# The score mask of the last layer's narrow heads, moved from TensorE's banks to a VectorE add-and-maximum

## The edit

Only the last layer's calls, which pass a row mask, are touched. The mask matmul into the score banks is gone; for each bank VectorE issues two instructions of 128 x 256 that add the mask to the scores, write the sums to a tile of SBUF that nothing reads, and keep the row maximum. As this maximum is not negated, two of the four splitting steps multiply by -1. The waits for the four banks' maxima now stand together ahead of the query-key matmuls.

```diff
+    masked = c.roped[:, :, :].rearrange("p j (t k) -> p (j t) k", k=S)
...
-                    else:
-                        pe.matmul(scores[u][:, :], c.ident_bf[:, :],
-                                  row_mask[:, b * QT:(b + 1) * QT, :].rearrange("p t k -> p (t k)"), start=True, stop=False)
                 for t in range(QT):
                     for u in range(per):
                         mm = pe.matmul(scores[u][:, t * S:(t + 1) * S],
                                        c.qparts[rows(u), g, (b * QT + t) * P:(b * QT + t + 1) * P],
-                                       c.kparts[rows(u), g, b * S:(b + 1) * S], start=False, stop=(t == QT - 1 or row_mask is None),
-                                       skip_group_check=row_mask is None)
+                                       c.kparts[rows(u), g, b * S:(b + 1) * S],
+                                       start=(t == 0 and row_mask is not None), stop=True, skip_group_check=True)
...
-                    dve.tensor_reduce(c.nm[:, i % 2, u, :], scores[u][:, :].rearrange("p (t k) -> p t k", t=QT),
-                                      AX.X, ALU.max, negate=True).then_inc(maxed, 1)
+                    if row_mask is None:
+                        dve.tensor_reduce(c.nm[:, i % 2, u, :], scores[u][:, :].rearrange("p (t k) -> p t k", t=QT),
+                                          AX.X, ALU.max, negate=True).then_inc(maxed, 1)
+                    else:
+                        for t in range(QT):
+                            best = dve.tensor_tensor_reduce(masked[:, u * QT + t, :], scores[u][:, t * S:(t + 1) * S],
+                                                            row_mask[:, i // GN * QT + t, :], 1.0, LOWEST, ALU.add, ALU.max,
+                                                            c.nm[:, i % 2, u, t:t + 1])
+                        best.then_inc(maxed, 1)
...
-                v.link(dve.tensor_copy(high, nm))
-                v.link(dve.tensor_tensor(c.nm_rest[:, :, :], nm, high, ALU.subtract))
+                if row_mask is None:
+                    v.link(dve.tensor_copy(high, nm))
+                    v.link(dve.tensor_tensor(c.nm_rest[:, :, :], nm, high, ALU.subtract))
+                else:
+                    v.link(dve.tensor_scalar(high, nm, -1.0, None, ALU.mult))
+                    v.link(dve.scalar_tensor_tensor(out=c.nm_rest[:, :, :], in0=nm, scalar=-1.0, in1=high, op0=ALU.mult,
+                                                    op1=ALU.subtract))
```

## What the kernel has to compute

```python
q = _split_heads(query @ Wq.T + bq)      # [4, 16, 256, 8]
k = _split_heads(key @ Wk.T + bk)
v = _split_heads(key @ Wv.T + bv)
scores = jnp.einsum('bhqd,bhkd->bhqk', q, k) / jnp.sqrt(jnp.float32(DK))
scores = jnp.where(attn_mask == 0, jnp.float32(-60000.0), scores)
weights = jax.nn.softmax(scores, axis=-1)
out = jnp.einsum('bhqk,bhkd->bhqd', weights, v)
```

## The kernel as it stood

| what | us |
|---|---|
| median of 3 runs (lowest to highest) | 1367.29 (1366.02 to 1367.43) |
| the profiled execution, its own time | 1366.68 |
| its span in the trace | 1364.8 |
| TensorE matmul busy | 1206.1 (88%) |
| VectorE busy | 882.2 (65%) |
| ScalarE busy | 699.4 (51%) |
| row maxima of the narrow heads (L961), both layers | 79.5 (128 of 683 ns) |

### One profiled run, no edit

The page is one execution under the profiler, slowest core; times in us unless marked ns, Lnnn a source line. Parts: engine busy times, 40 slices in busy tenths (PEclk is TensorE's granted clock), DMA queues, the critical chain, the costliest instruction groups (busy, mean ns, idle before and its releaser), DMA issues. The chain is left out here.

```text
span 1364.8 us, 23803 instructions
## 1 busy us (share of the span) xinstructions
PE 1206.1 (88%) x8298; PEld 790.5 (58%) x8314; DVE 882.2 (65%) x2703; ACT 699.4 (51%) x1937; POOL 300.3 (22%) x600
## 2 busy tenths in 40 slices
PE   1888788989999989989989989989999878897895
PEld 0354566755766756756746756746657644344584
DVE  2568546677767667677577678487677466567531
ACT  0466332327737547647448558458467235653232
POOL 2300000002604403405204405205216000001335
PEclk9998888999999999999989999999999988999997
DMA  5200000020010020010020010100000050001043
GB/s 153 84 1 1 1 0 1 1 78 3 1 63 1 1 79 1 1 63 1 12 69 1 1 63 1 60 21 1 1 1 1 3 160 1 1 1 36 17 112 30
DMA packets 41554, 38.65 MB, mean 28 GB/s; under 512 B 3561, under 2 KB 34847, under 8 KB 41436
## 3 DMA queue, kind: packets, MB, share of 16 engines
q1 hardware_dynamic: 31708, 31.44, 7.3%
q0 software_dynamic: 3280, 2.44, 1.2%
q10 hardware_dynamic: 6448, 3.24, 0.9%
HBM read 34.15 MB, written 3.96 MB: 28 GB/s over the span
## 5 line engine op out<-in xcount | busy, mean ns | idle before, releaser
L1256 POOL TENSOR_SCALAR probsT<-probsT,pair_inv 128x256 f32<-128x256 f32 x256 | 117.5, 484 | 695.3 <-DVE pair_inv L1181 695.3
L1225 DVE TENSOR_REDUCE pair_neg_max<-bank 128x2 f32<-128x512 f32 x256 | 160.1, 682 | 40.7 <-PE bank L1069 40.7
L1187 DVE COPY probsT<-bank 128x512 f32<-128x512 f32 x192 | 127.5, 677 | 57.9 <-PE bank L1089 57.9
L1301 ACT ACTIVATE roped<-bank,pair_neg_max 128x256 f32<-128x256 f32 x256 | 117.8, 486 | 36.4 <-DVE pair_neg_max L1225 36.4
L1301 ACT ACTIVATE probsT<-bank,pair_neg_max 128x256 f32<-128x256 f32 x256 | 117.7, 485 | 35.6 <-DVE pair_neg_max L1225 35.5
L1256 POOL TENSOR_SCALAR roped<-roped,pair_inv 128x256 f32<-128x256 f32 x256 | 117.3, 485 | 79.7 <-DVE pair_inv L1181 79.7
L1069 PE MATMUL bank<-kT,qT 64*128 64x256 f32 x1024 | 130.7, 383 | 0.0
L1104 PE MATMUL bank<-probsT,v_tok 128*64 128x256 f32 x1024 | 124.6, 385 | 0.0
L1069 PEld LDWEIGHTS bank<-kT,qT 64*128 64x128 f32 x1024 | 95.5, 187 | 23.2 <-issue 6.9
L1136 PE MATMUL bank<-w_attn,xT 128*128 128x512 f32 x192 | 97.2, 635 | 13.1 <-PEq L1485 6.1
L961 DVE TENSOR_REDUCE neg_max_heads<-bank 128x2 f32<-128x512 f32 x128 | 79.5, 683 | 34.7 <-PE bank L885 33.9
(11 more groups left out here) (353 smaller groups left out, 2254.7 us busy)
## 6 DMA issues: line engine op xcount, KB each, us to landing
w_attn<-in_L_xattn_Wq SPq DMA_DIRECT2D x4, 512.0 KB, 4.0
w_attn<-in_L_xattn_Wk SPq DMA_DIRECT2D x4, 512.0 KB, 5.0
w_attn<-in_L_xattn_Wv SPq DMA_DIRECT2D x4, 512.0 KB, 6.3
w_attn<-in_L_xattn_Wo SPq DMA_DIRECT2D x4, 512.0 KB, 7.2
ew<-in_L_xattn_ff_w SPq DMA_DIRECT2D x8, 256.0 KB, 2.9
w_attn<-in_L_xattn_cWq SPq DMA_DIRECT2D x4, 512.0 KB, 3.5
w_attn<-in_L_xattn_cWk SPq DMA_DIRECT2D x4, 512.0 KB, 4.9
w_attn<-in_L_xattn_cWv SPq DMA_DIRECT2D x4, 512.0 KB, 6.3
```

Source lines behind the costliest of these rows:

```text
L1187: dve.tensor_copy(c.probsT[:, s, :], turn_bank(4 * k + s)[:, :]).then_inc(copied, 1)
L1225: dve.tensor_reduce(c.pair_nmx[:, i % 2, s, :], scores[s][:, :].rearrange("p (t k) -> p t k", t=QT), AX.X, ALU.max, negate=True).then_inc( ...
L1256: done = pool.tensor_scalar(p, p, c.pair_inv[:, k % 2, s, t:t + 1], 1.0, ALU.mult, ALU.mult)
L1301: ex = act.activation(probs(i, s)[:, t, :], scores[s][:, t * S:(t + 1) * S], ACT.Exp, bias=c.pair_nmx[:, i % 2, s, t:t + 1], accum_out=c.p ...
```

## Expected

TensorE was taken to set the 4.90 us round, with VectorE needing as much after the change; rounds of 4.1 us save 14 x 0.8 = 11.2 us, the ends nearly cancel, giving 1356.0 us, from 1352.5 to 1361.5 us.

## Measured

The kernel now needs 0.86% less time.

The changed kernel takes 1354.66 us (median, 1351.63 to 1355.88) against 1366.71 us for the kernel before (1366.02 to 1367.43): 12.05 us less, a ratio of 0.9914, 95% interval 0.9900 to 0.9928 (four runs of each; the kernel before has one run more here than in its table above). The profiled execution took 1354.89 us with a span of 1353.1 us. The forecast was 1356.0 us.

What follows compares the result with a forecast made beforehand.

Steps and rivals of the forecast that it cites:

- TensorE sets the pace of a round: Last layer's narrow heads: TensorE bounds the 4.90 us round, and the four mask matmuls hold it 0.97 us, all on the path.
- VectorE then needs about 3.95 us: In each round, eight masked maxima (3.04 us) plus splitting (0.88 us) nearly match TensorE's 3.93 us; the round becomes 4.1 us.
- Fourteen distances from round to round: Two halves of eight rounds give fourteen steady distances, each 0.8 us shorter, 11.2 us in all.
- At the ends of a half: Earlier first scores and a chain from maximum to shift longer by 0.5 us nearly cancel at the ends of each half.
- The way to a slower kernel: Masked maxima cost 0.55 us each, VectorE needs 5.3 us a round, kernel ends near 1373 us; chance of slower 0.05.

## Looking back

### Why the prediction was right, and where its sum was off

The time fell as forecast, 1354.66 us measured for 1356.0 us predicted, 12.05 us less than before. The main cause is the TensorE time of the mask matmuls that wrote the mask into the score banks: in a steady round they held TensorE for 0.97 us, and the round fell by that, from 4.90 to 3.93 us. With only these matmuls taken out and VectorE's old maxima kept, the kernel took 1353.99 us and the round was 3.93 us as well; with them left in beside the new VectorE maxima it took 1367.37 us and the round was 4.90 us. The new VectorE work gives nothing; in a steady round it is hidden, and at the ends it costs about 0.5 us.

- *TensorE sets the pace of a round, and the mask matmuls are all on its path.* Right: matmuls fill 11.81 of 11.81 us over three rounds after the change.
- *VectorE then needs about 3.95 us, eight maxima at 0.38 us, the shift waits for the splitting, and the round is 4.1 us.* This step failed by its size. The 0.38 us came from one row of another layer, the slower of a pair: the other of that pair, with the same operands, took 0.35 us. Here the distance is 0.345 us, 2.76 us for eight. The step from 3.95 to 4.1 us, 0.15 us, had no row behind it. VectorE's own round, seen where it ran without a gap, is 3.61 us. TensorE's 3.93 us stayed the longer, the shift did not wait, and a steady round gained 0.97 instead of 0.8 us.
- *Fourteen distances from round to round, seven in each half, at 0.8 us, 11.2 us.* The sum, 11.23 us, was met by luck, by two errors that cancel: the steady distances gain 0.97 us, and the early ones are no steady distances. The first of each half gains -0.05 and 0.43 us, mostly because the 18 filler matmuls ahead of the second scores took 3.67 and 3.76 us, at a mean granted clock of 0.57 and 0.56, where they had taken 2.78 and 3.02 us at 0.76 and 0.70. The third, where TensorE waited 0.55 us for ScalarE's exponentials in the first half, gains 0.09 and 0.48 us; the second gains 1.25 and 1.28 us.
- *At the ends of a half the earlier first scores and the longer chain from maximum to shift nearly cancel.* This missed: the first maxima of the halves start 1.82 and 1.27 us earlier, and the chain costs 0.26 us in each, not 0.5, so the ends give 2.57 us. In the first half of the kernel before, the mask matmuls there ran at the granted clock of 0.50, three of them shown with 1.49 us.
- *The way to a slower kernel, a masked maximum of 0.55 us.* It did not happen, at 0.345 us.

The stretch of the trace that holds both halves is 13.8 us shorter, the medians differ by 12.05 us; the rest of the span varies by some 3.7 us between profiles of the same work. So that the time came out within 1.4 us of the forecast is in part luck: the ends gave 2.57 us that were not counted, and the rest of the profiled span was 2.1 us longer.

### What to carry to other kernels

In this kernel the work moved off TensorE was gained in full in the steady rounds, 0.97 us of 0.97, because the next engine's own round, 3.61 us, was still the shorter one. So cost that round before the move, by the distance between the starts of instructions (0.345 us) and not by their length (0.42 us), and read that distance from more than one row: the same instruction gave 0.35 and 0.38 us in one pair. The first rounds of a stage and its ends had other limits here (fillers at a low clock, the exponentials of ScalarE) and want a sum of their own. Taking still more work off TensorE did not pay: without the mask matmuls of the flipped scores as well, TensorE waited for VectorE and ScalarE, its clock fell, and the time rose to 1362.26 us.

### What was not expected of the hardware

With four more matmuls of 512 columns per round left out (the mask of the flipped scores), the kernel became slower, 1362.26 us against 1354.66 us. In its first half TensorE's matmuls were busy only 1.56 of 3.00 us, the granted clock then fell from 1.00 to 0.50, and rounds that took 3.93 us in the changed kernel took 4.85 us. The clock stayed at 0.50 although the matmuls then filled 19.26 of 19.41 us. In the second half it also fell, after 2.07 busy of 3.00 us, but it was back about 3 us later, and the rounds behind that took 3.61 us; why it came back so much sooner there stays open.

A masked maximum of 256 elements, adding and keeping the maximum in one pass, starts every 0.345 us, while the plain reduction of 512 starts every 0.60 us ((2.48 - 0.68) / 3, with 0.68 us the mean length of one): the mask costs VectorE 0.09 us a bank.
